# Layer 1 attention over part of the sources during the adjacency stream, joined to the rest by running maxima; layer 0 in lists of four tiles; tile 0 earlier

## What was changed

- The layer 0 lists become one for every quad of four tiles (16 lists instead of 14; their slots sum to 283 instead of 279).
- For the first ten quads VectorE also marks, in each list, the neighbours in the first 16 tiles (the first quarter of the table), and writes a second list with those alone (`EARLY_SLOTS`, 119 slots in all).
- Layer 1 over these short lists is an "early" job per quad. It needs only the first four quads of layer 1's table. Seven of the ten run in the stream's timetable, three between the stream and the other layer 1 jobs. Each leaves an unnormalised sum, its maximum and its sum of weights.
- The rest of layer 1 is eight jobs of eight tiles (149 slots in all) instead of ten of three, four or eight tiles (237 slots in all). Their lists leave out what the early jobs took. For the first five of them by number the early sum enters as one more column, with its maximum as score (`merged`).
- Tile 0's dense pieces of layer 0 go from steps 10 to 37 to steps 6 to 16, with more buffers for their loads.
- The gather buffers become places in one tile, so a job no longer always waits for the third job before it; the mean row is copied into each job's first slot.

```diff
+COLUMNS = 79
+
+
+
+
+
+BIG = SKIP
+SPLIT = 10
+INSIDE = 7
...
+SLOTS_0 = (30, 25, 21, 24, 20, 20, 18, 16, 15, 16, 13, 13, 15, 12, 12, 13)
+UNITS = [Unit(max(1, G4 * q), 3 if q == 0 else 4, SLOTS_0[q], 2 if q < 6 else 1) for q in range(QUADS)]
+ALWAYS_0 = (16, 14, 12, 12, 10, 10, 10, 8, 8, 8, 6, 6, 6, 6, 6, 6)
+KEPT = [sum(u.slots for u in UNITS[:k]) for k in range(QUADS + 1)]
...
+DENSE_AT = (6, 8, 9, 10, 12, 13, 14, 16)
+DENSE_LOAD = ((4, 3), (6, 3), (7, 3), (8, 3), (10, 3), (12, 1), (13, 1), (15, 3))
+DENSE_ROWS = (0, 1, 2, 3, 0, 1, 2, 0)
+JOINED = 18
...
+ORDER = (("layer 0", 0, 12, 16, 18, 18), ("layer 0", 1, 15, 18, 20, 20), ("layer 0", 2, 18, 21, 23, 23),
+         ("layer 0", 3, 20, 23, 25, 25), ("layer 0", 4, 25, 28, 30, 30), ("layer 0", 5, 29, 32, 34, 34),
+         ("layer 0", 6, 33, 36, 38, 38), ("layer 0", 7, 36, 39, 40, 40), ("layer 0", 8, 40, 42, 43, 45),
+         ("early", 0, 42, 44, 45, 0), ("layer 0", 9, 44, 46, 47, 49), ("early", 1, 46, 48, 49, 0),
+         ("layer 0", 10, 48, 50, 51, 53), ("early", 2, 50, 52, 53, 0), ("layer 0", 11, 52, 54, 55, 57),
+         ("early", 3, 53, 55, 56, 0), ("layer 0", 12, 55, 57, 58, 60), ("early", 4, 57, 59, 60, 0),
+         ("layer 0", 13, 59, 61, 62, 62), ("early", 5, 61, 63, 64, 0), ("layer 0", 14, 63, 65, 66, 66),
+         ("early", 6, 64, 66, 67, 0), ("layer 0", 15, 67, 68, 69, 70)) + tuple(("early", q, 0, 0, 0, 0) for q in range(INSIDE, SPLIT))
+
...
+LAYER_1 = ((1, 23, 12), (0, 28, 14), (3, 16, 8), (2, 15, 8), (4, 13, 8), (7, 17, 10), (5, 19, 10), (6, 18, 10))
+for k, (o, slots, always) in enumerate(LAYER_1):
+    pair = (UNITS[2 * o], UNITS[2 * o + 1])
+    JOBS.append(Job("layer 1", pair[0].first, pair[0].n + pair[1].n, slots, always, QUADS + k, (2 * o, 2 * o + 1)))
...
+BUFFERS = 4
+NARROW = 8
+PLACES = ((0, 31, 57), (0, 18, 36, 54), (0, 24, 53))
+
+
+def place(j):
+    at = PLACES[0][j % 3] if j < NARROW else PLACES[1][(j - NARROW) % 4] if j < ONES else PLACES[2][(j - ONES) % 3]
+    return at, at + JOBS[j].width
+
+
+def lies_on(j):
+    lo, hi = place(j)
+    return max((i for i in range(j) if place(i)[0] < hi and lo < place(i)[1]), default=-1)
...
             def some_slots(j, first, last):
-                b = j % BUFFERS
+                job, b = JOBS[j], j % BUFFERS
+                q, at = job.quads[0], place(j)[0] + job.mean
                 for k in range(first, last):
+                    slot = idx_early[:, EARLY_AT[q] + k:EARLY_AT[q] + k + 1] if job.early else idx[job.list % 3][:, k:k + 1]
                     pool.indirect_dma_start(
-                        out=G[b][:, (k + 1) * ROW:(k + 2) * ROW], out_offset=None, in_=tabs[JOBS[j].layer],
-                        in_offset=bass.IndirectOffsetOnAxis(ap=idx[b][:, k:k + 1], axis=0),
-                        bounds_check=LAST_ROW, oob_is_err=False).then_inc(gathered[b], 16)
+                        out=G[:, (at + k) * ROW:(at + k + 1) * ROW], out_offset=None,
+                        in_=tabs[1][0:SPAN, :] if job.early else tabs[job.layer],
+                        in_offset=bass.IndirectOffsetOnAxis(ap=slot, axis=0),
+                        bounds_check=SPAN - 1 if job.early else LAST_ROW, oob_is_err=False).then_inc(gathered[b], 16)
                 pool.reg_add(landing[b], landing[b], 16 * (last - first))
 
-            def power_of(n):
-                u = POWERS[n]
...
             def gather(j, behind=False):
                 job = JOBS[j]
-                if j >= BUFFERS:
-                    pool.wait_ge(weighted, CHUNKS_TO[j - BUFFERS + 1])
-                pool.wait_ge(listed, j + 1)
+                if lies_on(j) >= 0:
+                    pool.wait_ge(weighted, CHUNKS_TO[lies_on(j) + 1])
+                if not job.early:
+                    pool.wait_ge(listed, job.list + 1)
                 some_slots(j, 0, 3)
                 if behind:
                     all_in(j - 1)
                 some_slots(j, 3, job.always)
-                for u in POW_IN.get(j, ()):
-                    power_of(POWERS.index(u))
-                pool.wait_ge(counted, j + 1)
-                pool.reg_load(longest, counts[0:1, j:j + 1])
+                if job.early:
...
+                if j == NARROW + 1:
+                    pool.wait_ge(early_stored, 16 * EARLY_QUADS)
...
+            def take_early(j):
+                job = JOBS[j]
+                act.wait_ge(summed, CHUNKS_TO[j + 1])
+                act.activation(acc[:, cols(job.first, F, job.n)], psS[1][:, 0:job.n * F], ACT.Copy).then_inc(early_taken, 1)
...
-                if at == 0 and j >= 1:
-                    pe.wait_ge(sums_taken, j)
+                if at == 0 and job.list >= 1:
+                    pe.wait_ge(sums_taken, job.list)
+                if at == 0 and job.early:
+                    pe.wait_ge(dense_taken, PIECES)
+                    if job.quads[0]:
+                        pe.wait_ge(early_taken, job.quads[0])
+                if at == 0 and j == ONES:
+                    pe.wait_ge(early_taken, SPLIT)
+                to = psS[1 if job.early else h]
                 pe.wait_ge(weighted, nth + 1)
                 for k in range(lo, hi):
-                    done = pe.matmul(psS[h][:, 0:n * F], ident[:, :], prod[nth % 2][:, (k - lo) * n * F:(k - lo + 1) * n * F],
-                                     start=(k == 0), stop=(k == job.width - 1))
+                    done = pe.matmul(to[:, 0:n * F], ident[:, :], prod[nth % 2][:, (k - lo) * n * F:(k - lo + 1) * n * F],
+                                     start=(k == 0), stop=(k == job.columns - 1))
                 done.then_inc(summed, 1)
 
...
+                if u < SPLIT:
+                    dve.tensor_scalar(key[0][:, 0:2 * w], both, float(2 ** PER_PART), float(BIG), ALU.is_lt, ALU.mult)
...
+                s, hold = unit.slots, slice(KEPT[u], KEPT[u] + unit.slots)
+                pick(u, raw, key[0][:, 0:2 * w], key[1][:, 0:2 * w], s)
+                dve.drain()
+                if u < SPLIT:
+                    dve.tensor_scalar(late[:, 0:s], raw[:, 0:s], float(BIG), float(SKIP), ALU.is_lt, ALU.mult)
+                    dve.scalar_tensor_tensor(kept[:, hold], raw[:, 0:s], float(BIG), raw[:, 0:s], ALU.is_lt, ALU.mult)
+                    dve.drain()
+                    dve.scalar_tensor_tensor(plain[:, 0:s], raw[:, 0:s], float(-BIG), late[:, 0:s], ALU.add, ALU.add)
+                    dve.drain()
+                    decode(u, plain)
+                else:
+                    dve.tensor_copy(kept[:, hold], raw[:, 0:s])
+                    decode(u, raw)
+
+            def make_list_1(l):
...
             def score(j):
-                job, b = JOBS[j], j % BUFFERS
-                n, s = job.n, job.width
+                job = JOBS[j]
+                n, s, w, q = job.n, job.width, job.columns, job.quads[0]
+                at = place(j)[0] * ROW
                 dve.wait_ge(neighbours_in, j + 1)
-                scores = G[b][:, 0:s * ROW].rearrange("p (a k r) -> p a k r", a=1, r=ROW)[:, :, :, SCORE_COL]
+                if job.mean:
+                    dve.tensor_copy(G[:, at:at + ROW], mean_row[:, :])
+                    dve.drain()
+                scores = G[:, at:at + s * ROW].rearrange("p (a k r) -> p a k r", a=1, r=ROW)[:, :, :, SCORE_COL]
                 own = wh[:, cols(job.first, ROW, n)].rearrange("p (c r) -> p c r", c=n)[:, :, OWN_COL:ROW]
-                zs = by_tile(z[:, 0:n * s], n)
+                every = by_tile(z[:, 0:n * w], n)
+                zs = every[:, :, 0:s]
+                penalties = pens_early[:, G4 * EARLY_AT[q]:G4 * EARLY_AT[q] + n * s] if job.early else pens[job.list % 3][:, 0:n * s]
+                top = early_max[:, job.first:job.first + n] if job.early else rowmax[:, 0:n]
                 dve.tensor_tensor(zs, scores.broadcast_to([P, n, s]), own.broadcast_to([P, n, s]), ALU.add)
+                if job.merged:
+                    dve.tensor_copy(every[:, :, s:w], early_max[:, job.first:job.first + n].rearrange("p (c a) -> p c a", a=1))
                 dve.drain()
                 dve.scalar_tensor_tensor(zs, zs, ALPHA, zs, ALU.mult, ALU.max)
                 dve.drain()
-                dve.tensor_tensor(zs, zs, by_tile(pens[b][:, 0:n * s], n), ALU.add)
-                dve.drain()
-                dve.tensor_reduce(rowmax[:, 0:n], zs, AX.X, ALU.max)
-                dve.drain()
-                dve.tensor_tensor(by_tile(e[j % 2][:, 0:n * s], n), zs,
-                                  rowmax[:, 0:n].rearrange("p (c a) -> p c a", a=1).broadcast_to([P, n, s]),
+                dve.tensor_tensor(zs, zs, by_tile(penalties, n), ALU.add)
+                dve.drain()
+                dve.tensor_reduce(top, every, AX.X, ALU.max)
+                dve.drain()
...
                     dve.wait_ge(exped, j + 1)
+                    if job.merged:
+                        dve.wait_ge(early_taken, job.quads[1] + 1)
                 if nth >= 2:
                     dve.wait_ge(summed, nth - 1)
```

(160 more changed lines are left out.)

272 lines of the change are left out of this document (145 added, 127 removed).

## The program it belongs to

```python
def layer(h, adj, Wh, a1, a2):
    e = jax.nn.leaky_relu((Wh @ a1)[:, None] + (Wh @ a2)[None, :], negative_slope=0.2)
    scores = jnp.where(adj > 0, e, -9e15)
    return jax.nn.elu(jax.nn.softmax(scores, axis=1) @ Wh)

h = jnp.maximum(_layernorm(x, axis=-1), 0.0)
x = x + layer(h, adj, h @ W0.T, ...)
h = jnp.maximum(_layernorm(x, axis=-1), 0.0)
x = x + layer(h, adj, h @ W1, ...)
```

## Baseline

| | |
|---|---|
| time, median of 3 runs | 1137.4 us (1137.09 to 1137.57) |
| profiled execution, its own time | 1132.89 us |
| its span in the trace | 1131.1 us |
| TensorE matmul busy | 771.7 us (68%) |
| VectorE busy | 650.5 us (58%) |
| ScalarE busy | 566.6 us (50%) |
| GpSimd busy | 534.7 us (47%) |
| mean granted TensorE clock | 0.811 |
| DMA | 298.41 MB, mean 264 GB/s |
| of it the queue of the 439 gathers | 7.84 MB, 3.6% of the 16 engines' span |

### One profiled run, no edit

One profiled execution on the slowest core, in us unless ns is written; L12 is line 12 of the kernel. 1 busy time (PEld: TensorE's weight loads), 2 busy tenths in 40 slices (PEclk: granted clock), 3 DMA queues, 4 the chain that ended last, 5 costly groups with the idle time before them and its releaser, 6 DMA issues.

```text
span 1131.1 us, 12987 instructions
## 1 busy us (share of the span) xinstructions
PE 771.7 (68%) x3664; PEld 554.1 (49%) x3664; DVE 650.5 (58%) x1847; ACT 566.6 (50%) x422; POOL 534.7 (47%) x493
## 2 busy tenths in 40 slices
PE   2656666857886777686787686846375966887644
PEld 1532223735664555363463464535264855766543
DVE  7342453867677463553465356565677677768335
ACT  5667676867867877868849768600211011000000
POOL 9207636154165230061052423540777776577770
PEclk9995556969788889787888899867567978888977
DMA  9999999999999999999989999600810101111010
GB/s 323 317 264 402 401 407 400 417 402 409 415 405 406 411 406 417 418 370 405 416 331 383 396 403 414 266 16 12 302 30 15 22 13 21 21 26 33 13 16 10
DMA packets 89291, 298.41 MB, mean 264 GB/s; under 512 B 48110, under 2 KB 50752, under 8 KB 56960
## 3 DMA queue, kind: packets, MB, share of 16 engines
q1 hardware_dynamic: 74528, 289.65, 66.6%
q0 software_dynamic: 14048, 7.84, 3.6%
q10 hardware_dynamic: 640, 0.07, 0.1%
HBM read 298.02 MB, written 6.51 MB: 269 GB/s over the span
## 4 chain that ended last, share of the span: by engine, by line
DMA 36%; PE 23%; DVE 10%; issue 10%; ACT 9%; POOL 7%; DVEq 2%; POOLq 1%; SPq 1%; ACTq 0%
DMA arena<-in_adj 35%; PE psS L822 16%; ACT arena L567 9%; POOL G L503 7%; PE psC L759 5%; DVE arena L1115 4%; PE psA L793 1%; PE psW L786 1%; SPq L386 1%; DMA G<-table,idx 1%; DVE kept L999 0%; DVE code L985 0%; POOLq L530 0%; DVE room L1138 0%; DVE arena L1190 0%
## 5 line engine op out<-in xcount | busy, mean ns | idle before, releaser
L503 POOL DMA_INDIRECT G<-table,idx x439 | 485.1, 1105 | 451.0 <-DVE idx L1025 214.9
L567 ACT ACTIVATE arena<-arena,minus_half 128x2048 bf16<-128x2048 int32 x252 | 501.2, 1999 | 153.2 <-DMA arena<-in_adj 143.2
L759 PE MATMUL psC<-arena,planes 128*128 128x342 bf16 x1512 | 319.2, 363 | 159.0 <-ACT arena L567 151.8
L822 PE MATMUL psS<-arena,ident 128*128 128x256 f32 (+1 forms) x1452 | 348.7, 403 | 78.4 <-DVE arena L1115 78.4
L822 PEld LDWEIGHTS psS<-arena,ident 128*128 128x128 f32 x1452 | 295.1, 207 | 127.8 <-issue 73.4
L759 PEld LDWEIGHTS psC<-arena,planes 128*128 128x128 bf16 x1512 | 155.7, 111 | 304.9 <-ACT arena L567 160.2
L1115 DVE TENSOR_TENSOR arena<-G,e 128x704 f32<-128x704 f32 (+10 forms) x276 | 212.2, 837 | 40.5 <-PE psS L822 40.1
L985 DVE MAX8 code<-psC 128x8 f32<-128x342 f32 x63 | 32.8, 520 | 262.1 <-PE psC L759 262.0
L586 ACT ACTIVATE e<-e 128x68 f32<-128x68 f32 (+12 forms) x24 | 7.0, 294 | 243.4 <-DVE e L1100 243.4
L513 POOL TENSOR_TENSOR rstd<-var,power 128x4 f32<-128x4 f32 (+1 forms) x14 | 15.9, 1139 | 115.5 <-DVE var L1164 90.8
L812 PE MATMUL psA<-ident,length 128*1 128x128 f32 x48 | 12.0, 343 | 75.5 <-DVE idx L1025 37.9
(11 more groups left out here) (153 smaller groups left out, 586.5 us busy)
## 6 DMA issues: line engine op xcount, KB each, us to landing
arena<-in_adj SPq DMA_DIRECT2D x252, 1024.0 KB, 13.6
G<-table,idx POOLq DMA_INDIRECT x439, 5.5
acc<-in_adj SPq DMA_DIRECT2D x8, 512.0 KB, 14.3
acc<-scores SPq DMA_DIRECT2D x8, 512.0 KB, 15.4
arena<-in_adj SPq DMA_DIRECT2D x8, 512.0 KB, 11.4
arena<-scores SPq DMA_DIRECT2D x8, 512.0 KB, 12.2
table<-wh SPq DMA_DIRECT2D x4, 528.0 KB, 12.8
table<-wh SPq DMA_DIRECT2D x16, 132.0 KB, 13.2
```

What stands on the lines that cost most here:

```text
L503: pool.indirect_dma_start(out=G[b][:, (k + 1) * ROW:(k + 2) * ROW], out_offset=None, in_=tabs[JOBS[j].layer], in_offset=bass.IndirectOffse ...
L567: act.activation(signs[n % SIGNS][:, 0:PART], ring[n % RING].bitcast(I32), ACT.Sign, bias=minus_half[:, :])\
L759: done = pe.matmul(psC[c][:, 0:WIDTH], planes[part * PER_PART + k], signs[n % SIGNS][:, k * WIDTH:(k + 1) * WIDTH], start=(part == 0 and k ...
L822: done = pe.matmul(psS[h][:, 0:n * F], ident[:, :], prod[nth % 2][:, (k - lo) * n * F:(k - lo + 1) * n * F], start=(k == 0), stop=(k == jo ...
```

## On the chip

Run time went up by 3.9%.

| | before | after |
|---|---|---|
| time, median | 1137.4 us (1137.09 to 1137.57, 4 runs) | 1181.01 us (1179.32 to 1185.06, 4 runs) |
| ratio | | 1.0389, 95% interval 1.036 to 1.0418 |
| profiled execution, its own time; its span | 1132.89; 1131.1 us | 1179.32; 1175.7 us |
| TensorE, VectorE, GpSimd busy | 771.7, 650.5, 534.7 us | 776.9, 690.7, 582.5 us |

A forecast was written before the change was run, and what follows sets the result against it. The adjacency stream was taken to bound the kernel to about 715 us, then layer 1. Sums from 872 us plus 189 and 13 gave 1074; 9 and 4 us made a 1087 us span, 6 more 1093 us (range 1068 to 1122).

The forecast's parts named there:

- the term for the stream: In the adjacency stream: some 100 more gathers on full DMA engines add 9 us, lists and waits in the timetable 4 us.
- 1.42 us a gather behind the stream: Behind the stream: one gather every 1.42 us, busy time and issue together, read from 206 gathers of the kernel before.
- The three early jobs outside: Between the stream and the full layer 1 jobs: three early jobs fit where GpSimd is busy 13.89 of 50 us.
- start as before: First two full layer 1 jobs: start as before, the second with 28 gathers instead of 30, summing near 872 us.
- the gain that was forecast behind the stream: Layer 1 behind the full table: at most 149 gathered slots instead of 237, at least 81 us less for GpSimd.
- the eight full jobs: Layer 1's end: from the second job's sums, 137 columns take 189 us to 1061, last ELU and store 13 us more.
- 1.38 us for each column of an eight-tile job: Eight-tile layer 1 jobs: gathering, weighing and summing together cost about 1.38 us a slot, 189 us for 137 columns.
- The way to the other side that was named: In the stream: in-order VectorE and TensorE hold up the encoding; stream ends 70 us later, time 1150 us; slower had chance 0.10.

## Afterwards

### Why the prediction was wrong

The forecast was 1093 us (1068 to 1122), faster by 4%; the kernel took 1181.01 us, 3.9% slower than the 1137.4 us before.

**The main cause.** The seven early jobs in the stream (layer 1 over the first 16 tiles, one job for every four tiles) put 92 more gathers on GpSimd there. From about 490 us on GpSimd goes from job to job with hardly a pause: 1.31 us a gather, and 5.3 us at the end of nearly every job in which it waits for the last one to land. A pair of early and layer 0 job took it 54.1 us at first and 47.3 us on average, while the stream had needed 42.4 us for the four tiles that bring the next pair. In the chain of waits of the changed kernel from 494 to 706 us, GpSimd's gathers make up 32%, their landing 22% and issue time 35%, and the adjacency loads are not among its parts. From 494 to 669 us of the kernel before, the loads led the chain with 30%. VectorE must score each job at a fixed place among the searches, so it waited for GpSimd (41.3 us), the signs and the loads stopped behind it, and the last search came at 786.4 us instead of 732.7. With the early jobs' gathers left out it came at 755.5 us and the kernel took 1149.04 us, and its ratio to the kernel before, timed again beside it at 1140.72 us, was 3.1 points less. With every gather kept and only the landing wait moved behind the next job's first four gathers it came at 759.8 us and the kernel took 1152.44 us, 2.8 points less. Of the 53.7 us this is the part between tiles 40 and 56: the stream took 206.9 us there, 174.5 before the change, 172.2 without the gathers and 177.1 with the wait moved.

**The step that failed** is the term for the stream, 13 us in all: "I add 9 us of stream and 4 us for lists and waits in the timetable". It charged the new gathers to the DMA engines, where they cost nearly nothing: their queue took 3.6% of a 1131.1 us span before (40.7 us) and 3.5% of 1175.7 us after (41.1 us), although there are 497 instead of 439. What they cost is time of the engine that issues them. The prediction counted GpSimd's 1.42 us a gather behind the stream and put the same price at nothing inside it, without a reason. The row that it read had GpSimd busy only 50.72 of 200 us there, but such a share hides the fixed landing wait of each job, which counts as idle, and the sequence: each layer 0 gather now stands behind an early one. Against 13 us forecast, 53.7 us more passed to the last search and 20.2 us more from there to GpSimd's last `rstd` power, which layer 1's table waits for.

**The second failed step**: "The three early jobs outside fit into the stretch where GpSimd is busy 13.89 of 50 us", and the first full jobs "start as before". GpSimd's time did suffice, but the first full job of layer 1 was given buffer columns in which early jobs still lay that VectorE had not weighed, behind dense pieces of tile 0. GpSimd sat idle for 28.15 us; from the last power to the first full gather went 39.6 us instead of 6.2. With the last two early jobs at other columns this stretch was 17.3 us and the kernel took 1160.02 us, 2.0 points less. Both repairs together took 1131.29 us, ratio 0.9944: the change is then worth 0.6%, and the gain that was forecast behind the stream pays for the rest.

**What held**: the eight full jobs. The forecast ran from the first gather at 794 us to an end at 1074 us, 280 us; measured were 274.5 us, and 337.2 before. It came from 1.38 us for each column of an eight-tile job; measured were 1.29 us on average over seven jobs, but 1.26 us from the job of 30 columns to the next and 1.69 us from the first of 18, so the price holds for the sum and not for single jobs. 133 gathers ran where at most 149 were counted. TensorE and VectorE did become the bound there: in the chain of waits from 965 us on, TensorE's sums make up 57% and VectorE's weighing 11%, GpSimd's gathers 1%, where before the change the gathers had been 30% and the sums 18%.

**The way to the other side that was named** was VectorE and TensorE, unable to take the early jobs beside the encoding, with 70 us and 1150 us as its price. The place was right, the size of the delay not far off (53.7 us to the last search), the time 31 us too low, and the engine mostly wrong. Their work is the smaller part: with three quarters of the early weighing and most of the summing left out, but all gathers kept, the kernel took 1164.19 us, 1.9 points less, and only 5.2 us of that before the last search. Left out on top of the gathers it was worth 1.7 points. So the gathers and that work are two costs, and removing each gave about the same gain with or without the other.

**Tile 0 in the early steps** is not a cause of weight: the stream was 19.7 us behind at tile 20 and 4.6 us behind at tile 40. That is read from the traces and was not tried by itself.

**What stays open.** Without gathers and nearly without work of the early jobs the last search still comes 10.1 us later than before. All of that and more arises in the last seven tiles, which took 64.1 us before, 80.7 us after and 76.3 us in that run; neither repair moved them. ScalarE waits there once for VectorE's input to a layer 0 job's ELU, with its signs behind it: 18.9 us after, 4.3 us before, 8.4 us without gathers and work. In the changed kernel the loads fall to 23 GB/s and less behind it (750.6 to 758.6 us). That points at the order of VectorE's tasks in these steps, but it was not tried by itself. The stretch to the last power is 12.3 us longer in that run (67.3 against 55.0). The candidates for it are the finer layer 0 lists, the second index lists on VectorE, and the gather of an early job put ahead of the last power; they were not separated. The gathers' traffic was not measured apart either, but with the landing wait moved, all gathers kept and the DMA engines full again, tiles 41 to 56 took only 4.9 us more than without the gathers, so it cost no more than about that. TensorE's granted clock was lower on average (0.793 against 0.811), but an encoding matmul took 361 ns against 363 ns before, so nothing points at the clock.

### What to carry to other kernels

Work moved under a stream that "leaves an engine idle" must fit between two events of that stream on the engine that issues it: add up issue time and the fixed wait at the end of each job per cycle, here 54 us at first and 47 us on average against 42 us, and do not go by the busy share of 200 us. Where such an engine waits for its last transfer before it starts the next job, let the next job's first transfers go out first: that reorder alone was worth 2.8 points here. When buffers become places in one pool, look up for every job which earlier job it lies on and when that one is consumed.

### What the runs showed of the hardware

A gather took longer to land beside the stream: in the changed kernel the median was 5.6 us between 490 and 760 us and 2.5 us behind 900 us, although it moved fewer bytes in the stream (2.06 MB for 148 gathers against 2.43 MB for 133). In the kernel before it was 5.8 us from 490 to 690 us and 2.5 us from 800 us on.

```profile
DMA to landing us min/median/max: 2.2/5.6/6.6
```

```profile
DMA to landing us min/median/max: 2.2/2.5/3.3
```

The Trainium skill, "DMA: Bandwidth & Descriptors", section "Anatomy of one DMA — SWDGE (gpsimd) path", gives a DMA issued by GpSimd a fixed cost of about 2.0 us, most of it the wait until the last byte is confirmed. The 2.5 us behind the stream are near that, and in the stream this trace shows more than double, 5.6 us.

The number of gathers also said little of their bytes: 58 more gathers moved 7.87 MB instead of 7.84 MB on the same queue, in 15904 instead of 14048 packets.
